# Two transformer layers behind a mixer: deviations spread by transposes, the mixer's last norm at tile ends, weights prepared over several sequences

### What is the reference?

```python
x = x + mamba2(layernorm(x))                       # the mixer, 16 heads, 64 states
y = layernorm(x)
for l in range(2):                                 # the layers
    h = shift_token(y)
    q, k, v = split(h @ wqkv[l], 3)                # 8 heads of 64
    q, k = rotary_xpos(l2norm(q) * qs, l2norm(k) * ksc)
    y = y + local_attention(q, k, v) @ wo[l]       # windows of 64
    h = shift_token(y)
    h = (h - mean(h)) / sqrt(var(h) + 1e-5) * lg + lb
    a, g = split(h @ w1[l] + b1[l], 2)
    y = y + (a * gelu(g)) @ w2[l] + b2[l]
out = x + y
```

### What does the change do?

The products that spread the inverse deviations become transposes of the same operands. Four steps of the mixer's last norm move from slots "B" and "C" to the end of VectorE's tile, the inverse root on GpSimd one tile on, and the turn on TensorE one tile on. The weights of layer 1 and their tables are prepared piece by piece in the third tile of sequences 2 to 7 of layer 0 and no longer all behind sequence 1; w1 of layer 0 is split in sequence 1. The first bias of layer 1 stays behind sequence 1.

```diff
--- before.py
+++ after.py
@@ -1136,8 +1136,7 @@
 
                 has(pe, rstd_done, G)
                 for t in range(first, end):
-                    mm = pe.matmul(bank[:, t * P:(t + 1) * P], rstd[:, t:t + 1].broadcast_to([P, P]), ident,
-                                   start=True, stop=True)
+                    mm = pe.transpose(bank[:, t * P:(t + 1) * P], rstd[:, t:t + 1].broadcast_to([P, P]), ident)
             elif name == "out":
 
                 if G[0] < DEPTH - 1:
@@ -1353,6 +1352,8 @@
                 act.wait_ge(w1s_done, 3 * l)
 
             act.activation(w1s[:, :], w[l][:, F_1:F_1 + 2 * HID], ACT.Copy, scale=vec[:, l, 6:7]).then_inc(w1s_done, 1)
+
+        def split_w1(l):
             act.wait_ge(w1s_done, l * 3 + 1)
             act.activation(w1s_parts[0][:, l, :], w1s[:, :], ACT.Copy).then_inc(w1s_done, 1)
 
@@ -1373,14 +1374,20 @@
 
         early = {2: early_tokens, 3: lambda: early_weights(0), 4: lambda: early_weights(1), 5: early_masks}
 
-        def after(l, s):
-            if (l, s) == (0, 0):
-                first_part_w1(0)
-            elif s == 1 and l + 1 < DEPTH:
-                act.wait_ge(w_loaded, 16 * (DEPTH - 1))
-                for n in range(3):
-                    first_part_wqkv(l + 1, n)
-                first_part_w1(l + 1)
+        def prepare(l, s):
+
+            if l == 0:
+                if s == 0:
+                    first_part_w1(0)
+                elif s == 1:
+                    split_w1(0)
+                elif s < 5:
+                    act.wait_ge(w_loaded, 16 * (DEPTH - 1))
+                    first_part_wqkv(1, s - 2)
+                elif s == 5:
+                    first_part_w1(1)
+                elif s == 6:
+                    split_w1(1)
 
         def half(name, G):
             cols = tokens_in(G)
@@ -1424,7 +1431,7 @@
                 half(name, B)
 
         def main():
-            over_layers(act, tile, after)
+            over_layers(act, tile)
             finish()
 
         def tile(l, s, t):
@@ -1490,6 +1497,8 @@
                     has(act, q_full, seq_back(l, s, 1), NT)
                 tokens_of(seq_back(l, s, -1), 1 - odd)
             f_slot(l, s, t, "B", half)
+            if t == 2:
+                prepare(l, s)
             f_slot(l, s, t, "C", half)
             mixer_end(act_end, l, s, t, "C")
 
@@ -1573,9 +1582,9 @@
             dve.tensor_tensor(w1s_parts[1][:, l, :], w1s[:, :], w1s_parts[0][:, l, :].bitcast(F32),
                               ALU.subtract).then_inc(w1s_done, 1)
 
-        def tables(l):
-
-            for i in range(2):
+        def tables(l, of=(0, 1)):
+
+            for i in of:
                 scale = scales[:, l, i:i + 1, :].broadcast_to([P, NT, DH])
                 dve.tensor_tensor(cos_t[l][:, :, i, :], tab[:, 2 * i, :, :], scale, ALU.mult).then_inc(tab_done, 1)
                 for a, b in ((0, 32), (32, 0)):
@@ -1625,14 +1634,18 @@
                 dve.memset(part, 0.0).then_inc(cleared, 1)
 
         def after(l, s):
-            if (l, s) == (0, 0):
-                rest_of_w1(0)
-            elif s == 1 and l + 1 < DEPTH:
-                for n in range(3):
-                    rest_of_wqkv(l + 1, n)
-                rest_of_w1(l + 1)
+            if s == 1 and l + 1 < DEPTH:
                 first_bias(l + 1)
-                tables(l + 1)
+
+        def prepare(l, s):
+
+            if l == 0:
+                if s in (2, 6):
+                    tables(1, (0 if s == 2 else 1,))
+                elif 2 < s < 6:
+                    rest_of_wqkv(1, s - 3)
+                elif s == 7:
+                    rest_of_w1(1)
 
         def x_of(G):
             s, a, b = taken(G)
@@ -1777,6 +1792,9 @@
                     has(dve, top_done, G, 2 * u + e + 1)
                     dve.tensor_tensor(less[:, h, :], scores, top[:, h].unsqueeze(2).broadcast_to([P, 4, P]),
                                       ALU.subtract).then_inc(less_done[0], 1)
+            mixer_end(dve_end, l, s, t, "end")
+            if (l, s, t) == (0, 1, 2):
+                rest_of_w1(0)
 
         return early, main, dve_end
 
@@ -1818,7 +1836,7 @@
         def _(pe):
             early, main, ends_of = layers["tensor"](pe)
             ends = mixer["tensor"](pe, early)
-            ends_of |= {(0, 0, 0, "C"): ends["quarter"], (0, 0, 1, "B"): ends["out"], (0, 1, 0, "C"): ends["turn"]}
+            ends_of |= {(0, 0, 0, "C"): ends["quarter"], (0, 0, 1, "B"): ends["out"], (0, 1, 1, "C"): ends["turn"]}
             main()
 
         @block.scalar
@@ -1832,15 +1850,15 @@
         def _(pool):
             early, main, ends_of = layers["gpsimd"](pool)
             ends = mixer["gpsimd"](pool, early)
-            ends_of |= {(0, 0, 3, "B"): ends["norm"]}
+            ends_of |= {(0, 1, 0, "B"): ends["norm"]}
             main()
 
         @block.vector
         def _(dve):
             early, main, ends_of = layers["vector"](dve)
             ends = mixer["vector"](dve, early)
-            ends_of |= {(0, 0, 0, "C"): ends["combine"], (0, 0, 1, "B"): ends["out"], (0, 0, 1, "C"): ends["sums"],
-                        (0, 0, 2, "B"): ends["squares"], (0, 0, 3, "B"): ends["variance"], (0, 1, 0, "C"): ends["norm"]}
+            ends_of |= {(0, 0, 0, "C"): ends["combine"], (0, 0, 1, "B"): ends["out"], (0, 0, 1, "end"): ends["sums"],
+                        (0, 0, 2, "end"): ends["squares"], (0, 0, 3, "end"): ends["variance"], (0, 1, 0, "end"): ends["norm"]}
             main()
```

### What does the profiler show before the change?

How to read it: one execution, slowest core, us unless ns; L and a number is a source line. 1 busy time by engine, 2 the same in 40 slices (tenths; PEclk the granted TensorE clock), 3 DMA queues, 4 the chain that set the end, 5 groups by cost and what they waited for, 6 DMA issues and landing times.

```text
span 1028.8 us, 28753 instructions
## 1 busy us (share of the span) xinstructions
PE 960.9 (93%) x11010; PEld 713.2 (69%) x11010; DVE 829.3 (81%) x1621; ACT 701.7 (68%) x1238; POOL 645.6 (63%) x509
## 2 busy tenths in 40 slices
PE   5999999999997779999999999999999999999987
PEld 2656766766666567677776877777768777777765
DVE  3487787787869789888889888888888888888763
ACT  4677587587684466686776867867768577676663
POOL 1424534533637776787777877878778778786830
PEclk9999899899989899999999999999999999999999
DMA  3400000000001210010101011101011111111000
GB/s 111 131 5 6 2 6 6 2 6 6 3 25 49 52 33 17 23 27 18 32 17 27 23 27 24 28 17 33 17 24 37 27 33 30 25 36 35 22 18 21
DMA packets 21026, 27.82 MB, mean 27 GB/s; under 512 B 3292, under 2 KB 13084, under 8 KB 20508
## 3 DMA queue, kind: packets, MB, share of 16 engines
q1 hardware_dynamic: 20892, 25.98, 9.9%
HBM read 8.18 MB, written 2.10 MB: 10 GB/s over the span
## 4 chain that ended last, share of the span: by engine, by line
PE 53%; POOL 13%; DVE 11%; issue 10%; ACT 9%; DVEq 0%; POOLq 0%; ACTq 0%
PE f_bank L1110 14%; PE m_G L453 5%; POOL f_ssq L1546 5%; PE f_bank L1296 5%; PE f_bank L1153 4%; PE f_bank L1319 4%; POOL f_rot L1550 3%; PE m_Y L339 3%; DVE f_hT_rest L1592 2%; POOL f_rot L1537 2%; PE f_bank L1281 2%; ACT m_CT L553 2%; DVE f_ssq L1732 2%; DVE m_AG L791 2%; ACT f_probs L1445 2%
## 5 line engine op out<-in xcount | busy, mean ns | idle before, releaser
L1537 POOL TENSOR_TENSOR f_rot<-f_rot,f_by_sin 128x512 f32<-128x512 f32 x128 | 169.4, 1327 | 113.8 <-DVE f_by_sin L1725 113.8
L622 POOL TENSOR_SCALAR_AFFINE_SELECT m_AG<-m_AG 128x512 f32<-128x512 f32 x128 | 97.4, 783 | 161.5 <-DVE m_AG L791 161.3
L1546 POOL TENSOR_TENSOR f_ssq<-f_ssq,half_neg 128x16 f32<-128x16 f32 x64 | 187.5, 2929 | 5.3
L1550 POOL TENSOR_TENSOR f_rot<-f_rot,f_ssq 128x1024 f32<-128x1024 f32 x64 | 121.8, 1903 | 10.0 <-POOL f_ssq L1546 1.3
L791 DVE TENSOR_TENSOR m_AG<-m_G,m_decay 128x512 f32<-128x512 f32 x128 | 82.3, 684 | 49.5 <-PE m_G L453 46.8
L1776 DVE TENSOR_REDUCE f_top<-f_bank 128x4 f32<-128x512 f32 x128 | 87.8, 686 | 24.0 <-PE f_bank L1319 24.0
L1722 DVE TENSOR_TENSOR f_rot<-f_bank,f_cos 128x512 f32<-128x512 f32 x128 | 87.5, 683 | 18.7 <-ACT f_sq L1438 18.6
L1438 ACT ACTIVATE f_sq<-f_bank 128x512 f32<-128x512 f32 x128 | 75.9, 593 | 36.2 <-PE f_bank L1110 29.2
L1451 ACT ACTIVATE f_V_here<-f_bank 128x512 f32<-128x512 f32 x64 | 38.3, 599 | 87.3 <-PE f_bank L1110 87.3
L1110 PE MATMUL f_bank<-f_wqkv_first,f_hT_first 128*128 128x512 f32 x192 | 95.1, 495 | 0.0
L1778 DVE TENSOR_TENSOR f_less<-f_bank,f_top 128x512 f32<-128x512 f32 x128 | 88.5, 692 | 4.4
(11 more groups left out here) (168 smaller groups left out, 2433.3 us busy)
## 6 DMA issues: line engine op xcount, KB each, us to landing
f_V_prev<-f_V_here SPq DMA_DIRECT2D x112, 130.0 KB, 2.3
f_w<-wf SPq DMA_DIRECT2D x2, 1557.0 KB, 7.3
X<-x SPq DMA_DIRECT2D x8, 256.0 KB, 2.9
out<-X SPq DMA_DIRECT2D x7, 256.0 KB, 2.8
m_w_whole<-wm SPq DMA_DIRECT2D x1, 1096.0 KB, 7.0
m_of_i<-m_cum_parts SPq DMA_DIRECT2D x48, 8.0 KB
m_of_j<-m_cum_parts SPq DMA_DIRECT2D x48, 8.0 KB
const<-consts SPq DMA_DIRECT2D x1, 720.0 KB, 4.4
```

The lines of the kernel that those rows point to most:

```text
L622: pool.affine_select(ag, ag, pattern=[[0, NT], [1, P]], compare_op=ALU.is_ge, fill=0.0, base=0, channel_multiplier=-1).then_inc(causal_don ...
L1537: pool.tensor_tensor(rot[:, u % 2, part], rot[:, u % 2, part], by_sin[:, part], ALU.add).then_inc(rot_done[0], 1)
L1546: pool.tensor_tensor(rnorm[:, :], ssq_c[:, :], half_neg[:, :], ALU.pow).then_inc(rnorm_done[0], 1)
L1550: pool.tensor_tensor(heads, heads, rnorm[:, :].unsqueeze(2).broadcast_to([P, 2 * HEADS, DH]), ALU.mult).then_inc(unit_done[0], 1)
```

### What were the times without the change?

| what | before |
|---|---|
| device time, median of 3 (lowest, highest) | 1034.58 us (1030.57, 1035.27) |
| the profiled execution, its span | 1030.66 us, 1028.8 us |
| TensorE matmuls busy | 960.9 us, 93% |
| VectorE busy | 829.3 us, 81% |
| ScalarE busy | 701.7 us, 68% |
| GpSimd busy | 645.6 us, 63% |
| mean granted TensorE clock | 0.98 |

### Faster or slower?

Run time went down by 1.1%.

| | before | after |
|---|---|---|
| device time, median (lowest, highest) | 1032.57 us (1029.81, 1035.27) | 1021.88 us (1019.66, 1024.15) |
| ratio to before, 95% interval | | 0.9892 (0.9865 to 0.9918) |
| the profiled execution's time, its span | 1030.66 us, 1028.8 us | 1021.34 us, 1019.4 us |
| TensorE matmuls busy | 960.9 us | 951.4 us |
| VectorE, GpSimd busy | 829.3, 645.6 us | 831.4, 646.3 us |

The account below looks back on a forecast made before the run. It took TensorE, 93% busy, to bound the layers. It summed 8 us for the deviations and 8.5 us for the handover to 16.5 us, from 1034.6 us to 1018 us, range 1010 to 1027 us.

Parts of the forecast that it names:

- the deviations' transposes are cheaper on TensorE: Sixteen layer passes: four fp32 products take 1.06 us, four transposes about 0.46 us, saving about 0.6 us per sequence and layer.
- TensorE bounds both layers, so that 8 us of it are kept: Layer passes: sixteen savings make 9.6 us; 8 us taken, as TensorE first waits 0.22 us and later work may be unready.
- the squares at the tile's end win 2 us: Handover: VectorE's squares no longer delay that tile's sums, behind which one TensorE stop of up to 4.0 us follows; 2 us.
- the turn one tile later wins the 3.8 us of its stop: Handover: turning the mixer's last normalised tokens one tile later takes away TensorE's 3.8 us wait for them.
- about 1 us comes back from the clock: Handover: matmuls after the long stops ran slower, so about 1 us comes back.
- The forecast's terms for the handover: Handover, 325 to 440 us: the turn, the squares, the first bias's stop and slower matmuls, summed to 8.5 us.
- the stop of 1.9 us behind the first bias goes: Handover: this TensorE stop comes from the burst of weight preparation ahead on VectorE; dealt out, its 1.9 us goes.
- the dealt work falls in idle time: Weight preparation: the same amount of work, dealt into tiles where VectorE and ScalarE have idle time; no cost was put on it.
- The side named as the strongest against it: Tile-end work and third-tile pieces delay table products; GpSimd's chain stops TensorE seven times or more: 1041 us; slower 0.03.

### Why the kernel got faster, and where the prediction missed

The main cause of the measured 10.7 us is two of the three parts: the transposes in place of the fp32 products, and the mixer's last norm moved to tile ends. With these two alone the kernel took 1024.0 us beside 1032.4 us (ratio 0.9913), with all three 1021.9 us (0.9892), and the two intervals overlap. The moved norm shortens TensorE's stops in the handover from the mixer to the layers, which alone it took from 125.6 to 122.3 us; the transposes take work off TensorE behind it. Alone, the transposes gave a ratio of 0.9951, the norm 0.9941, the dealing of the weights' preparation 0.9988, which its interval does not tell from 1.

The forecast was 1018 us, 16.5 us less than before. The time came within its range and in its direction, but with two thirds of the gain, and in part by luck: the forecast started from 1034.6 us, the kernel before has 1032.6 us with a fourth execution, and 3.6 us of what the two profiled executions differ by lie where the change did nothing.

- That the deviations' transposes are cheaper on TensorE: right, with the size a little off. The forecast had 0.6 us a sequence, from 1.06 to 0.46 us; the traces show 1.06 to 0.55 us, 0.51 us.
- That TensorE bounds both layers, so that 8 us of it are kept: this step failed. It was read from TensorE's 93% and from idle time that the forecast placed elsewhere, and over seven intervals between sequences (from the fourth sequence of layer 0 to the third of layer 1) TensorE was even busy for 285.4 of 289.4 us. But GpSimd's chain (sums clamped, inverse roots, rotated rows scaled) stood only 0.28 us ahead of TensorE in the tile behind the deviations. With the transposes alone TensorE reached the rotated rows as GpSimd released them, and the mean of the seven intervals went from 41.34 to 41.16 us. With GpSimd's scaling cut to the queries' half as well, it went to 40.89 us; with the scaling cut and the fp32 products kept it stayed at 41.34 us. In the later intervals of layer 1 TensorE has four more transposes in that tile and GpSimd stood 0.72 us ahead or more; there the last three kept 0.5 us each. Behind the first three sequences the transposes alone gave 4.1 us, not 8 (1.3 us in the seven intervals, 2.1 us in the five after them, 0.7 us at the end). In the full change the seven intervals kept none of it, 289.6 us, because of the dealing.
- That the squares at the tile's end win 2 us: right. With the norm's part alone the first of the handover's three intervals went from 37.8 to 35.6 us. That the turn one tile later wins the 3.8 us of its stop: this step failed. The stop went, but the other two intervals lost only 0.2 and 1.0 us. GpSimd took over: its stops for TensorE on the rotated rows grew from 7.7 to 10.9 us. The inverse root moved into the next sequence's first tile, ahead of that tile's clamp on GpSimd, and the product for the normalised tokens stands ahead of the next tile's table products on VectorE.
- That about 1 us comes back from the clock: not seen. The granted clock of the handover was 0.95 before and 0.94 after. The forecast's terms for the handover also add up to 8.7 us, where it wrote 8.5.
- That the stop of 1.9 us behind the first bias goes: right, but beside the other parts a stop of 2.3 us for the deviations came in its place. Alone the dealing took 3.6 us out of the handover. That the dealt work falls in idle time: this step failed too. Beside the other two parts it brought 1.4 us in the handover and cost 1.4 us in the seven intervals behind it (288.2 us without it, 289.6 us with it). Each piece stands on VectorE ahead of work that GpSimd needs for the deviations and the rotated rows, and puts them, and then TensorE, back by about 0.2 us.
- The side named as the strongest against it, pieces in the third tile that reach TensorE through GpSimd, is real, but 1.4 us in size; the forecast had put it at some 6 us above the time before.

What stays open: the layers explain 5.8 us of the 9.4 us between the two profiled executions' spans (1028.8 and 1019.4 us), and the medians have 10.7 us. The profiled execution of the kernel before took 1030.7 us, 1.9 us less than its median, that of the kernel after 0.5 us less. The other 3.6 us of the spans lie in the mixer ahead of the layers, in instructions that the change left alone, and whose length went from 302.1 to 306.4 us over the eight kernels profiled. The mean granted clock does not order these lengths: 303.6 us at 0.94, 306.4 us at 0.96. Each kernel was profiled in one execution, so whether the change shortens the mixer in the mean is not shown.

### What carries over to other kernels?

A busy share of 93% does not say that work taken off that engine is kept: look how far ahead of it each engine that it waits for stands, at the place behind the saving. Here 0.28 us of lead took a saving of 0.51 us down to about 0.18 us, and no wait in the profile before showed it. Work that is dealt out is not free because its tile has idle time: what counts is which engine waits for what stands behind it. Where these pieces would cost nothing was not tried; the one put at a tile's end had a stop of 2.3 us behind it. And when runs vary by a few us, intervals between marks of the same instruction in two traces can resolve 0.1 us where medians do not, if the granted clock is the same in both; the mixer's did not repeat so.

### What did the runs show of the hardware?

An fp32 product with the identity left two records for each 128x128 tile (8 for four, 1.06 us), the transpose of the same operands one (4 for four, 0.55 us). One transpose took 273 ns, in either kernel. The Trainium skill, "TensorE: Matmul & The Clock Gate", Part 4, tells of some 275 ns for a transpose inside a kernel (of bf16); the trace agrees for fp32.

The mixer's squares took 1.00 us in the median of eight, and 2.27 us at the tile's end, issued while GpSimd's scaling of the rotated rows ran:

```profile
345.83 2.29 POOL L1559 TENSOR_TENSOR f_rot<-f_rot,f_ssq 128x1024 f32<-128x1024 f32 x1
```

That one took 2.29 us where 1.90 us is usual; VectorE's centring had started just ahead of it, and the squares ended 0.54 us behind it. The w1 split, 0.86 us before, took 2.19 us from 388.27 us on, and GpSimd's scaling of that tile ran from 387.83 to 389.74 us, at its usual length:

```profile
388.27 2.19 DVE L1582 TENSOR_TENSOR f_w1s_part<-f_w1s,f_w1s_part 128x682 fp32r<-128x682 f32 x1
```

```profile
387.83 1.91 POOL L1559 TENSOR_TENSOR f_rot<-f_rot,f_ssq 128x1024 f32<-128x1024 f32 x1
```

So in these overlaps the operation that started second was the longer one, on either engine, and work moved to a tile's end ran into it. The Trainium skill, "SBUF — State Buffer", section "Who interferes with whom", says that a VectorE instruction with two inputs in SBUF contends with a GpSimd instruction that reads there, and that the one issued second waits for the other. The w1 split agrees: 389.74 plus 0.86 us is 390.60 us and it ended at 390.46 us; the squares ended 0.46 us sooner than that would give with 1.00 us, which these spans, rough on GpSimd, don't settle.
